# The third k/v tile of a chunk placed behind one more block of layer 1

## The edit

In `both` of TensorE the projection of k/v tile 2 (the third) moves from ahead of block 4 of layer 1 to behind it, so that tiles 2 and 3 follow each other. No other engine's order is changed.

```diff
@@ -697,8 +697,8 @@
                 project_kv(a, 0, wp, direct=2)
                 project_kv(a, 1, wp, direct=2)
                 layer1(f, 3)
+                layer1(f, 4)
                 project_kv(a, 2, wp, direct=2)
-                layer1(f, 4)
                 project_kv(a, 3, wp, direct=2)
                 layer1(f, 5)
                 pe.wait_ge(s_kv, (a - 2) * T + T)
```

## The computation

```python
x = x + layernorm(attention(layernorm(x), Wq, bq, Wk, bk, Wv, bv, Wo, bo))
x = x + layernorm(ffn(layernorm(x), k0, k1, k2, s0, s1, s2))

# attention (cosformer, 16 heads of 16; idx = pi/2 * (1..L)/L)
q, k, v = relu(x @ Wq.T + bq), relu(x @ Wk.T + bk), x @ Wv.T + bv
q_, k_ = concat(q * sin, q * cos), concat(k * sin, k * cos)
kv = einsum('nld,nlm->ndm', k_, v)
z = 1 / max(einsum('nld,nd->nl', q_, k_.sum(axis=1)), 1e-4)
out = (einsum('nld,ndm->nlm', q_, kv) * z) @ Wo.T + bo

# ffn (weights are +1 or -1)
h = s0 * (concat(x, -x) @ w0);  h = relu(h) * 2     # layer 0, 512 -> 1024
h = s1 * (h @ w1);              h = relu(h) * 2     # layer 1, 1024 -> 1024
h = s2 * (h @ w2)                                   # layer 2, 1024 -> 256
```

## Where the time went without the edit

| | before |
|---|---|
| time, median of 3 (lowest to highest) | 949.83 us (949.80 to 949.89) |
| the profiled execution: its time, its span | 949.32 us, 947.6 us |
| TensorE matmul busy | 930.0 us (98%) |
| VectorE busy | 652.4 us (69%) |
| ScalarE busy | 441.0 us (47%) |
| GpSimd busy | 100.9 us (11%) |
| granted TensorE clock, mean | 0.997 of full |

### Its profile

The page is one execution under the profiler, slowest core; times in us unless marked ns, Lnnn a source line. Parts: engine busy times, 40 slices in busy tenths (PEclk is TensorE's granted clock), DMA queues, the critical chain, the costliest instruction groups (busy, mean ns, idle before and its releaser), DMA issues.

```text
span 947.6 us, 17768 instructions
## 1 busy us (share of the span) xinstructions
PE 930.0 (98%) x6382; PEld 553.4 (58%) x6382; DVE 652.4 (69%) x1524; ACT 441.0 (47%) x876; POOL 100.9 (11%) x126
## 2 busy tenths in 40 slices
PE   9999889999999999999999999999999999999997
PEld 6788655665656556565564646555555555555644
DVE  7787889657776767777578585857575857576243
ACT  5777555545544544444434343443434343434232
POOL 0110021102020110202002020201011111101000
PEclk9999999999999999999999999999999999999999
DMA  8342313240513305131140504141414141111010
GB/s 240 93 101 74 71 46 79 56 90 1 124 22 66 78 0 125 19 80 43 35 89 17 106 21 101 24 98 26 96 29 93 32 90 44 22 44 23 1 23 23
DMA packets 29159, 57.90 MB, mean 61 GB/s; under 512 B 7617, under 2 KB 10433, under 8 KB 29121
## 3 DMA queue, kind: packets, MB, share of 16 engines
q1 hardware_dynamic: 26960, 49.54, 21.4%
q0 software_dynamic: 2160, 7.87, 5.3%
HBM read 24.35 MB, written 16.25 MB: 43 GB/s over the span
## 4 chain that ended last, share of the span: by engine, by line
PE 90%; DVE 6%; ACT 1%; SPq 1%; DMA 1%; issue 1%; ACTq 0%; DVEq 0%
PE ffp L405 39%; PE wp L405 17%; PE acc L405 15%; PE yp L405 13%; PE acc L460 2%; PE wp L509 1%; PE yp L489 1%; PE wp L423 1%; SPq L330 1%; DMA xa<-x 1%; DVE den L1189 1%; DVE h_lo L1037 1%; DVE att L1173 0%; ACT xn L782 0%; DVE ln_a_stats L1042 0%
## 5 line engine op out<-in xcount | busy, mean ns | idle before, releaser
L405 PE MATMUL ffp<-h_hi,w 128*128 128x512 f16 x704 | 267.3, 380 | 0.0
L405 PE MATMUL ffp<-h_lo,w 128*128 128x512 f16 x704 | 266.8, 379 | 0.0
L1037 DVE SCALAR_TENSOR_TENSOR h_lo<-ffp,h_hi 128x512 f16<-128x512 f32 x152 | 104.0, 688 | 146.1 <-ACT h_hi L839 146.1
L839 ACT ACTIVATE h_hi<-ffp 128x512 f16<-128x512 f32 x152 | 90.1, 593 | 161.1 <-PE ffp L405 161.0
L405 PE MATMUL acc<-h_hi,w 128*128 128x512 f16 x320 | 121.4, 379 | 0.0
L405 PE MATMUL acc<-h_lo,w 128*128 128x512 f16 x320 | 121.3, 379 | 0.0
L405 PEld LDWEIGHTS ffp<-h_hi,w 128*128 128x128 f16 x704 | 68.8, 98 | 89.0 <-issue 11.3
L405 PEld LDWEIGHTS ffp<-h_lo,w 128*128 128x128 f16 x704 | 69.0, 98 | 77.2
L405 PE MATMUL yp<-w,h_hi 128*128 128x256 f16 x496 | 110.4, 273 | 0.0
L405 PE MATMUL yp<-w,h_lo 128*128 128x256 f16 x496 | 110.2, 273 | 0.0
L1539 POOL DMA_DIRECT2D out<-fo x15 | 13.4, 894 | 547.9 <-ACT fo L845 547.9
(11 more groups left out here) (249 smaller groups left out, 1669.5 us busy)
## 6 DMA issues: line engine op xcount, KB each, us to landing
q_dup<-q_all SPq DMA_DIRECT2D x256, 64.0 KB
x1n<-x SPq DMA_DIRECT2D x16, 512.0 KB, 3.3
out<-x1n SPq DMA_DIRECT2D x15, 512.0 KB, 2.8
out<-fo POOLq DMA_DIRECT2D x15, 512.0 KB, 5.3
xa<-x SPq DMA_DIRECT2D x14, 512.0 KB, 3.4
pos_rows<-pos_rows_in SPq DMA_DIRECT2D x16, 256.0 KB
h_hi<-k SPq DMA_DIRECT2D x2, 512.0 KB, 8.9
xa<-x SPq DMA_DIRECT2D x2, 256.0 KB, 2.8
```

The costliest lines, as they stand in the source:

```text
L405: return nc.tensor.matmul(dst, lhs, rhs, start=start, stop=stop)
L839: nc.scalar.activation(dst, hidden_bank(n, second)[:], ACT.Relu).then_inc(s_hh, 1)
L1037: return nc.vector.scalar_tensor_tensor(out=dst, in0=src, scalar=scalar, in1=hi, op0=sign_op, op1=ALU.subtract)
```

## Forecast, written ahead of the run

The prediction took TensorE to bound the first loop, so that a new wait in each of five passes adds in full: 949.83 + 2.3 = 952.1 us, between 950.9 and 953.0, with chance 0.67 of slower.

## Measured

Run time stayed within half a per cent, up by 0.26%.

| | before | after |
|---|---|---|
| time, median (lowest to highest), 20 runs each | 950.68 us (949.39 to 952.84) | 952.78 us (951.73 to 955.47) |
| ratio to before, 95% interval | | 1.0026 (1.0020 to 1.0032) |
| the profiled execution: its time, its span | 949.32, 947.6 us | 952.10, 950.4 us |
| TensorE matmul busy | 930.0 us | 931.0 us |
| VectorE busy | 652.4 us | 652.1 us |

A forecast was written before the change was run, and what follows sets the result against it.

The forecast's parts named there:

- TensorE bounds the loop: First loop, five passes: the chain of waits runs through TensorE's matmuls without a gap, so any new wait adds in full.
- 0.03 that the new order gives back: First loop on TensorE: fewer changes between k/v and fp16 blocks were to give back a few hundredths of a us per pass.
- The wait's size in a looped pass: Block 5 of layer 1 waits for VectorE's h_lo of block 3 and starts 0.47 us later, perhaps 0.1 more.
- The 0.1 us for a late weight load: Block 5 of layer 1: its first weights would be loaded only behind the wait, perhaps 0.1 us more.
- The rival: Real hand-off from TensorE to VectorE is earlier than modelled: only 0.2 to 0.3 us per pass, 951.1 us; no separate chance.
- The two tiles side by side cost nothing: k/v tiles 2 and 3 on TensorE: same amount of work, fewer block changes, a few hundredths of a us back per pass.
- Block 6 is not delayed: Layer 1: block 6 needs h_lo of block 4, ending near 402.7, over 2 us before it is wanted.
- The fifth pass: The peeled pass of the first loop, counted like the four looped ones at 0.46 to 0.55 us.
- The base of the sum: Time of the whole kernel before the change, taken as 949.83 us, to which the predicted loss was added.
- The other term: Loss over the first loop: five times 0.46 to 0.55 us, or 2.3 to 2.7 us, entered as 2.3.

## Looking back

### Why the prediction was right in mechanism and a little small in size

**What the change costs, and where.** In each of the five passes of the first loop, block 5 of layer 1 started about 0.50 us late on TensorE (0.64 us in the last pass). It waited for the h_lo of block 3, the low part of that block's relu. VectorE's fixed order keeps this h_lo behind the bias and relu of k/v tile 2, and the change makes that tile arrive 3.47 us later. With only VectorE's order changed, h_lo ahead of the tile's bias, the five passes took 276.30 us instead of 278.94, against 276.47 before the change, and the ratio to the kernel before was 1.0000 (0.9991 to 1.0010). That is the main cause.

**TensorE bounds the loop, so a wait is added in full: right.** The step from pass to pass grew by 0.44 to 0.49 us in the four looped passes, which is about the wait of 0.50 less 0.03 that the new order gives back, and nothing later made it up.

**The wait's size in a looped pass: right.** Forecast was 0.47 us plus up to 0.1, with h_lo ending 1.65 us behind tile 2. Measured were 402.80 less 401.15, the same 1.65, and a start 0.06 us behind that. The 0.1 us for a late weight load did not show. Where only the relu was taken off the path, the wait fell to 0.17 us; where another bias and relu were put on it, it rose to 1.87 us. It follows the length of VectorE's list. The rival, a hand-off so early that only 0.2 to 0.3 us remain per pass, falls with the 0.44 to 0.49 us that each looped pass lost.

**The two tiles side by side cost nothing: right.** With the two tiles together one block earlier and VectorE's order as it was, the passes took 276.30 us, 0.17 less than before the change.

**Block 6 is not delayed: right.** The h_lo of block 4 ends at 404.32 (it starts at 403.64), and block 6 is due behind `transpose_x2`, which starts at 406.48.

**The fifth pass: missed.** The prediction took one pass, the fourth, five times. The fifth is peeled, written out behind the loop, and it cost 0.62 us. There VectorE steps from the bias of tile 2 to its relu in 0.80 us instead of 0.72, and the bias starts 0.09 us behind the tile instead of 0.03:

```profile
459.00 0.69 DVE L1095 TENSOR_TENSOR kv<-wp,bkv_row 128x512 f32<-128x512 f32 x1 [3.15 <-PE wp L405]
459.80 0.30 DVE L1102 TENSOR_SCALAR k_f<-kv 128x256 f32<-128x256 f32 x1
```

This could be read in the kernel before, from the bias and relu of tile 3 in the same pass, 0.79 us apart:

```profile
458.21 0.69 DVE L1095 TENSOR_TENSOR kv<-wp,bkv_row 128x512 f32<-128x512 f32 x1 [2.96 <-PE wp L405]
459.00 0.29 DVE L1102 TENSOR_SCALAR k_f<-kv 128x256 f32<-128x256 f32 x1
```

Those steps held nothing up then and did after. Why they are longer in the peeled pass is open.

**The base of the sum: the step that failed.** The forecast was "949.83 + 2.3 = 952.1". The base, 949.83 us, was the median of three runs that agreed within 0.09 us; over 20 runs the kernel before has a median of 950.68, which is 0.85 us more. So the point of 952.1 lies only 1.4 us, or 0.15%, above the base that was measured, where the change costs 2.5 us, or 0.26% (interval 1.9 to 3.0 us), and it is 0.7 us under the 952.78 of the changed kernel. The other term was small too, but by less: the five passes were booked at the low end of their 2.3 to 2.7 us, and they cost 2.47. With 950.68 as the base the same sum gives 953.0, 0.2 us from the median measured. As a difference to its own base the forecast was 0.24%. The mechanism held, and 952.78 lies inside the range stated, but within 0.22 us of its upper edge.

### What to carry to other kernels

When work moves on the engine that sets the pace, follow each of its consumers in the order of their own engine. An early instruction that waits for the moved work also holds back all that stands behind it, here an h_lo whose input had been ready for 4.2 us. A move in one engine's order often needs the matching move in the others; here moving one line of VectorE took the whole loss away. For effects of a few tenths of a per cent, compare the steps of a loop in the traces and read a wait from start to start. Weigh peeled passes by themselves, and take the base of a forecast from enough runs to see their spread.

### What the runs showed of the hardware that was not expected

Three runs within 0.09 us were no measure of the spread: the kernel before ran from 949.1 to 952.57 us in 27 further runs. The traces show where the spread lies. Six kernels were traced, the two of the change and four that reorder the changed one. The `transpose_x2` ahead of the loop starts at 185.10 us before the change and 185.44 after it, and at 185.39 with h_lo ahead of tile 2, 187.27 with the pair of tiles one block earlier, 187.16 with the relu behind h_lo and 186.50 with tile 3's bias and relu ahead of h_lo. That is up to 2.2 us apart, in code that is the same in all six. The five passes of the two kernels without the wait both take 276.30 us, although the span of one is 947.7 us and that of the other 949.6; 1.88 of those 1.9 us are already there ahead of the loop.

Up to 1.4 us of it come from the first 40 us: the transposition near 40 us starts between 40.40 and 41.83 us, in the same order of kernels at 40.40, 40.76, 40.67, 41.83, 41.63 and 41.06. Ahead of it the chain of waits goes through a load of x, which took 4.15 us in the first of these traces, 4.32 in the next two and 4.66, 5.22 and 4.38 in the last three. Why that differs was not tested.

Another 0.7 to 0.8 us go with a fall of TensorE's clock. From the transposition near 40 us to the one near 185 us the first three kernels take 144.7 us, the other three 145.4 to 145.5. Between 131 and 137 us the granted clock was 1.00 in the first three and 0.72 in the other three, as in the kernel before and the one with the pair of tiles earlier (stretch, its length, busy us and instructions of TensorE, its weight loads, VectorE, ScalarE and GpSimd, granted clock, DMA share, GB/s):

```profile
131.00:137.00 6.00, 5.58 (x89) 3.54 (x90) 4.16 (x7) 3.47 (x7) 0.00 (x0) 1.00 0.50 178
131.00:137.00 6.00, 4.66 (x79) 3.85 (x80) 4.12 (x7) 3.42 (x7) 0.00 (x0) 0.72 0.38 137
```

From 133 to 134 us it was 0.50 in all three of them, the lower level of 1.2 GHz, and 64 small matmuls of the sums took 1.92 us instead of 1.06 in the kernel with the pair earlier. Ahead of this stretch TensorE had stood idle for 2.0 us in all six traces, waiting for `ob`, the tile from ScalarE that it transposes next; why the clock then fell in three of them and not in the others is open. The times of the 27 runs go with the clock: the five with a mean granted clock of 0.998 or 0.999 took 949.1 to 950.13 us, the eight with 0.994 or less 950.69 to 952.57.
